# Attention values of a key tile issued as two halves of the queries, one in each step

## What was changed

While maxima are still taken (up to step 233), the value matmuls of a key tile are issued as two halves of the queries: columns 0 to 255 in the even step (`values0`), columns 256 to 511 in the odd step (`values1`), which sits between the odd step's scores and its maxima units. Each half is four matmuls of 256 columns in place of four of 512; the waits stay ahead of the first half, and `pv_done` is given by the second. In the steps after that the values of a tile are still issued in one step, but as two sets of four matmuls of 256 columns. The accumulator's copy moves from the second step of a group to the third, where it already was at the end.

```diff
--- before.py
+++ after.py
@@ -70,11 +70,13 @@
     s, p, g = c % SLOTS_PER_GROUP, c % PERIOD, c // SLOTS_PER_GROUP
     behind = 1 <= g <= NGROUP
     late = int(c > STEPS - LEAD + 1)
-    if behind and s == 1 + late:
+    if behind and s == 2:
         yield "copy_out", g - 1
     if c < STEPS:
         yield "scores", c
-    if 2 <= c <= STEPS + 1 and s % 2 == late:
+    if 2 <= c <= STEPS - LEAD + 1:
+        yield ("values0", "values1")[s % 2], (s // 2 - 1) % KT
+    elif 2 <= c <= STEPS + 1 and s % 2:
         yield "values", (s // 2 - 1) % KT
     if s % 2 and c + LEAD < STEPS:
         yield "max", c + LEAD - 1
@@ -598,7 +600,7 @@
                             pool.wait_ge(misc_free, turn.at())
                             hold(3 + half)
                             pool.tensor_tensor(rows, rows, prj[:, half, :], ALU.add).then_inc(x1_added, 1)
-                        if what == "values":
+                        if what in ("values", "values0"):
                             pv.step()
                         elif what == "set_v":
 
@@ -1217,21 +1219,26 @@
                                 pe.matmul(scores_bank(c, j), k6[0:AROWS, head, kt * P:(kt + 1) * P], q6[0:AROWS, head, :],
                                           start=True, stop=True).then_inc(st_ready, 1)
                                 st.step()
-                        elif what == "values":
-
-                            g = (c - (3 if c > STEPS - LEAD else 1)) // SLOTS_PER_GROUP
-                            if n == 0:
-                                group.step()
-                                pe.wait_ge(v_set, group.at())
-                                if c >= SLOTS_PER_GROUP:
-                                    pe.wait_ge(o_copied, group.at(-1))
-                            pv.step()
-                            pe.wait_ge(exp_done, pv.at() * HG)
-                            for j in range(HG):
-                                mm = pe.matmul(bank(6)[j * 2 * D:(j + 1) * 2 * D, :],
-                                               v_ones[:, n, g % G * HG + j, :], pexp[n % NP][:, j, :],
-                                               start=(n == 0), stop=(n == KT - 1))
-                            mm.then_inc(pv_done, 1)
+                        elif what in ("values", "values0", "values1"):
+
+                            g = (c - (3 if what == "values" else 2)) // SLOTS_PER_GROUP
+                            if what != "values1":
+                                if n == 0:
+                                    group.step()
+                                    pe.wait_ge(v_set, group.at())
+                                    if c >= SLOTS_PER_GROUP:
+                                        pe.wait_ge(o_copied, group.at(-1))
+                                pv.step()
+                                pe.wait_ge(exp_done, pv.at() * HG)
+                            for half in {"values": (0, 1), "values0": (0,), "values1": (1,)}[what]:
+                                at = slice(half * T // 2, (half + 1) * T // 2)
+                                for j in range(HG):
+                                    mm = pe.matmul(bank(6)[j * 2 * D:(j + 1) * 2 * D, at],
+                                                   v_ones[:, n, g % G * HG + j, :], pexp[n % NP][:, j, at],
+                                                   start=(n == 0 and half == 0), stop=(n == KT - 1),
+                                                   skip_group_check=True)
+                            if what != "values0":
+                                mm.then_inc(pv_done, 1)
                         elif what == "turn_out":
                             pe.wait_ge(o_copied, group.at(to_out(c)))
                             take_turn()
```

## What the kernel has to compute

```python
def _L0_xattn_ref(x, context, w_qkv, w_proj, b_proj):
    ...
    qkv = (x @ w_qkv.T).reshape(B, N, 3, H, D).transpose(2, 0, 3, 1, 4)
    q, k, v = (qkv[0], qkv[1], qkv[2])
    ...
    k = jnp.concatenate([extra_k, k], axis=2)
    v = jnp.concatenate([extra_v, v], axis=2)
    attn = jnp.einsum('bhnd,bhmd->bhnm', q * scale, k).astype(jnp.float32)
    attn = jax.nn.softmax(attn, axis=-1).astype(dtype)
    out = jnp.einsum('bhnm,bhmd->bhnd', attn, v)
    out = out.transpose(0, 2, 1, 3).reshape(B, N, C)
    return out @ w_proj.T + b_proj
...
x = x + jnp.tanh(g_xattn[0]) * _L0_xattn_ref(_layernorm(x, axis=-1), ctx_2048, ...)
x = x + jnp.tanh(g_ffn[0]) * _L0_ffn_ref(_layernorm(x, axis=-1), ...)
```

## Baseline

| | |
|---|---|
| time of a run, median of 3 (lowest to highest) | 760.73 us (758.24 to 762.64) |
| span of the profiled execution | 760.0 us |
| TensorE busy | 664.7 us (87%) |
| VectorE busy | 502.8 us (66%) |
| ScalarE busy | 442.6 us (58%) |
| GpSimd busy | 260.2 us (34%) |
| exponentials L742: x512, mean of one | 276.0 us, 596 ns |
| maxima L886: x256, mean of one | 300.9 us, 1219 ns |
| score matmuls L1217: x512, mean of one | 160.3 us, 387 ns |
| maxima score matmuls L1131: x512, mean of one | 136.7 us, 383 ns |
| value matmuls L1231: x1024 records (two passes for each float32 matmul), mean of one | 138.9 us, 615 ns |

### One profiled run, no edit

One profiled execution on the slowest core, in us unless ns is written; L12 is line 12 of the kernel. 1 busy time (PEld: TensorE's weight loads), 2 busy tenths in 40 slices (PEclk: granted clock), 3 DMA queues, 4 the chain that ended last, 5 costly groups with the idle time before them and its releaser, 6 DMA issues.

```text
span 760.0 us, 12556 instructions
## 1 busy us (share of the span) xinstructions
PE 664.7 (87%) x3756; PEld 345.4 (45%) x3756; DVE 502.8 (66%) x770; ACT 442.6 (58%) x790; POOL 260.2 (34%) x300
## 2 busy tenths in 40 slices
PE   0879659999998999999999999996259999999994
PEld 0544212333242223343233333222149988999893
DVE  7588687887878878878878778803424654445640
ACT  1444226777766767766677766686125675455750
POOL 5258760001111270120441020612235444665443
PEclk9989889999999999999999999999569999999998
DMA  8979927443224054403423400103061554454222
GB/s 218 308 139 278 237 83 226 63 64 64 36 30 64 24 124 63 63 17 46 91 78 42 63 1 1 58 26 111 15 214 21 149 160 102 113 150 126 48 24 28
DMA packets 59017, 71.58 MB, mean 94 GB/s; under 512 B 7947, under 2 KB 47988, under 8 KB 58976
## 3 DMA queue, kind: packets, MB, share of 16 engines
q1 hardware_dynamic: 52256, 61.50, 34.7%
q0 software_dynamic: 6720, 9.61, 6.4%
HBM read 47.51 MB, written 24.22 MB: 94 GB/s over the span
## 4 chain that ended last, share of the span: by engine, by line
PE 39%; issue 28%; DVE 13%; POOL 8%; DMA 4%; ACT 3%; SPq 3%; POOLq 0%; DVEq 0%; ACTq 0%
PE ps L1362 12%; PE ps L1374 11%; DVE mx L886 5%; PE ps L1231 4%; PE ps L1217 3%; PE ps L1131 3%; ACT pexp L742 2%; POOL slot_rows L618 2%; PE ps L1181 2%; DMA q<-neg_parts 1%; DVE qk L875 1%; POOL neg_parts L490 1%; DMA q_parts<-parts 1%; DMA ctxk<-ctx_kT 1%; DVE xn L854 1%
## 5 line engine op out<-in xcount | busy, mean ns | idle before, releaser
L886 DVE TENSOR_REDUCE mx<-ps 128x1 f32<-128x1024 f32 x256 | 300.9, 1219 | 69.4 <-PE ps L1131 67.9
L742 ACT ACTIVATE pexp<-ps 128x512 f32<-128x512 f32 x512 | 276.0, 596 | 97.8 <-PE ps L1217 93.1
L1217 PE MATMUL ps<-q,k 99*128 99x512 bf16 x512 | 160.3, 387 | 4.6 <-ACT pexp L742 2.7
L1131 PE MATMUL ps<-k,q 96*128 96x512 bf16 x512 | 136.7, 383 | 17.9 <-DVE mx L886 17.3
L1231 PE MATMUL ps<-pexp,v_ones 128*32 128x512 f32 x1024 | 138.9, 615 | 0.7 <-ACT pexp L742 0.6
L1217 PEld LDWEIGHTS ps<-q,k 99*128 99x128 bf16 x512 | 42.9, 98 | 138.9 <-ACT pexp L742 118.9
L793 ACT ACTIVATE hid<-ps 128x512 f32<-128x512 f32 x64 | 38.4, 599 | 90.4 <-PE ps L1362 84.0
L1131 PEld LDWEIGHTS ps<-k,q 96*128 96x128 bf16 x512 | 47.1, 98 | 89.8 <-DVE mx L886 35.9
L490 POOL TENSOR_TENSOR neg_parts<-neg_m,held_p 16x128 bf16<-16x128 f32 x32 | 12.4, 389 | 206.5 <-ACT neg_m L679 205.2
L478 POOL TENSOR_TENSOR held_p<-held_p 128x1 f32<-128x1 f32 x70 | 28.5, 408 | 137.6 <-ACT prj L679 70.8
L1094 DVE TENSOR_TENSOR hid_lo<-hid,hid_hi 128x512 fp32r<-128x512 f32 x64 | 44.2, 691 | 43.3 <-ACT hid_hi L795 43.3
(11 more groups left out here) (139 smaller groups left out, 773.2 us busy)
## 6 DMA issues: line engine op xcount, KB each, us to landing
w_raw<-w SPq DMA_DIRECT2D x16, 1024.0 KB, 7.3
k<-k_parts SPq DMA_DIRECT2D x96, 128.0 KB, 4.8
q<-q_parts SPq DMA_DIRECT2D x96, 64.0 KB, 4.3
slot_rows<-empty SPq DMA_DIRECT2D x4, 1036.0 KB, 10.8
xe<-slot_rows SPq DMA_DIRECT2D x7, 518.0 KB, 4.5
k_parts<-c_parts SPq DMA_DIRECT2D x12, 256.0 KB, 6.1
q_parts<-parts SPq DMA_DIRECT2D x12, 256.0 KB, 4.3
k_parts<-parts SPq DMA_DIRECT2D x12, 256.0 KB, 4.7
```

Of the source, the lines that this page charges most:

```text
L742: act.activation(buf[:, 2 * pair + j, :], scores_bank(c, j), ACT.Exp).then_inc(exp_done, 1)
L886: dve.reduce_max(mx[:, group % 2, j:j + 1], bank(2 * (u % 2), 2).rearrange("p a t -> p (a t)"), AX_X).then_inc(max_done, 1)
L1131: mm = pe.matmul(bank(2 * (u % 2) + half), q6[0:KROWS, head, qt * P:(qt + 1) * P], k6[0:KROWS, head, half * 512:(half + 1) * 512], start=T ...
L1217: pe.matmul(scores_bank(c, j), k6[0:AROWS, head, kt * P:(kt + 1) * P], q6[0:AROWS, head, :], start=True, stop=True).then_inc(st_ready, 1)
```

## Expected

The prediction took TensorE's in-order queue to set the pace of undisturbed pairs of steps. About 88 pairs at 0.43 us gave 38 us, less some 8 us, for 791 us, range 775 to 806.

## On the chip

Run time went up by 6.3%.

The changed kernel takes 808.50 us (median of 4, 806.15 to 810.36), the kernel before 759.72 us in the same comparison (median of 4): a ratio of 1.0635, 95% interval 1.0606 to 1.0664, so 48.8 us slower. The profiled execution spans 804.5 us against 760.0, and 44.5 us is what the two traces can account for.

A forecast was written before the change was run, and what follows sets the result against it.

The forecast's parts named there:

- a deduction of 8 us: Taken off the loop's 38 us for pairs that VectorE's backlog limits and for the accumulator's copy, which then delays no exponentials.
- the sum: Whole loop: about 88 pairs growing by 0.43 us each, 38 us, less some 8 us; 791 us predicted.
- The pair of steps: TensorE's undisturbed pair, 2.88 us before: second block entry 0.10, half 0.57, score waiting for exponentials; 3.31, growth 0.43 us.
- the estimate behind the 0.57: From value matmul 0.615 less score fill (0.387 - 0.217): two passes stream in about 0.87 of 1.00, a half 0.57.
- The number of pairs that pay: Of VectorE's and TensorE's waits, 150 to 500 us, VectorE's 78 for maxima scores pay; whole loop about 88 pairs, 38 us.
- The other side: Halves without fixed cost, VectorE's backlog limiting most pairs, only the later copy showing: 757 us; faster 0.05, same 0.06.

## Review

### Why the prediction was wrong

**The outcome.** 791 us were forecast, 775 to 806; the kernel took 808.5, so the direction held, but the loss was 48.8 us in place of some 31. Two steps failed: a deduction of 8 us that had nothing behind it, and stalls of TensorE at its loop's jumps back, 8 to 11 us, that the sum did not have. The main cause, about 38 us of it, is that the halves make two values blocks in a pair of steps and leave the even step too short: an undisturbed pair of steps takes 3.33 us in place of 2.88. With the same halves issued one behind the other in one step the pair was 2.88 us again and the kernel took 772.0 us; with TensorE's loop of steps written out as well, it took 763.0 against 762.7 of the kernel before.

**The pair of steps: right.** The prediction composed it from a block of 0.57 us, 0.10 to enter it, and a second score that waits for the end of the even step's exponentials 1.51 us after its first score's start: 3.31 us. The trace shows 0.57, a load of the second score 1.56 us behind the start of the even step's scores, and 3.32 to 3.33. (In the estimate behind the 0.57 a sum slipped: 0.615 less 0.170, twice, is 0.89 and not 0.87 us of streaming, which would have made a half 0.56; it changes nothing that matters.) Both parts are shown by runs. With one maxima unit in each step the wait is gone and the pair is 3.08 us, so 0.24 was the wait. Without halves, but with the steps made unequal by the same move of a maxima unit, the pair is 3.32 us, all by the wait. What stays, 0.20, goes with the second block: 16 matmul records of 256 columns in one block take the same 1.00 us as 8 of 512, so it is neither the columns nor the number of matmuls, but going into the block and out of it once more. The block differs from its neighbours in two things, the 32-column form and the float32 type. The kernel before has float32 matmuls in the full form too, the transposes behind a group; its timeline:

```profile
295.85 1.03 PE L1131 MATMUL ps<-k,q 96*128 96x512 bf16 x4
296.72 0.60 PE L1239 MATMUL ps<-ident,o_t 128*128 128x128 f32 x4
297.15 0.60 PE L1217 MATMUL ps<-q,k 99*128 99x512 bf16 x2
```

The transposes start 0.87 us behind the start of four maxima matmuls of 0.217 each, so going from bf16 to float32 alone costs nothing, and the 32-column form is what is left; no run changed the form by itself. By the Trainium skill, TensorEngine Tiling (Array Packing), section Key Properties, changing the tiling mode drains TensorE; these numbers agree with it.

**The number of pairs that pay: close; the 8 us taken off behind it: wrong.** The prediction took 88 pairs for 38 us from the waits of VectorE, and then took off another 8 us for pairs limited by VectorE's backlog and for the copy. The starts of the accumulator's copies show that of the groups of 8 pairs only the one with the most routing work in each batch gives next to nothing, three groups in all (29.7, 31.2 and 31.2 us before; 30.6, 30.6 and 30.7 after); the plain ones pay 3.3 us. The change cuts the values of 116 pairs, so that is 116 - 24 = 92 pairs at 0.41, 38 us, and with TensorE's loop written out the change costs 800.8 - 762.7 = 38.1 us. So the count of 88 pairs already held what the backlog absorbs, and nothing more was to come off. The copy, moved alone, gave a ratio of 1.0002 (0.9976 to 1.0027): nothing was to be had there.

**What the sum lacked: the loop's own jump.** The prediction priced the 512 extra recorded matmuls and weight loads of a turn of TensorE's loop (64 steps, three turns) at nothing but their streaming. Between the two jumps the trace of before has 1190 of them on TensorE, that of after 1702. At each of the two jumps back TensorE then stands idle, 3.85 and 2.20 us in the changed kernel and 4.04 and 4.32 with both halves in one step, and behind both stalls of the changed kernel the granted clock is 0.50 or 0.51, the 1.2 GHz level, over the next 3.4 us. The kernel before only waits for ScalarE at its jumps, 1.29 and 0.96 us at full clock; the longer stall of TensorE takes the place of this wait. Writing the loop out took the stalls away. In the traces the two groups of 8 pairs with the jumps shrank by 7.4 us together (32.8 and 30.6 to 28.0 and 28.0); the medians fell by 7.7 us (808.5 to 800.8), and by 9.0 us where both halves stood in one step (772.0 to 763.0); against the kernel before in its own comparison the changed kernel lost 48.8 us with the loop and 38.1 without, 10.7 us less. By the Trainium skill, Runtime: NRT & Kernel Launch, section Instruction fetch mechanics, instructions are brought in by DMA in sequence, and a taken branch whose target is no longer held waits for that fetch. The trace agrees: with the smaller turn the instruction queue 8 carried nothing from 275 to 490 us, with the larger one 17 packets in the changed kernel and 20 with both halves in one step, and a stall at each jump.

**The sum as it should have been:** 38 for the pairs and 8 for the jumps, 46 us, some 806 us; with the 10.7 us of the other reckoning it is the measured 48.8. The profiled execution was 44.5 us longer than the one before; the other executions of the changed kernel took up to 4 us more than the profiled one, and why is not shown by any trace here.

**The other side.** That VectorE's backlog would limit most pairs, so that the cut costs nothing, held at most in three groups of the loop and nowhere else. Even there it was not the whole reason: in two of them the kernel before had 3.4 us at a granted clock of 0.50, and the third, at full clock, lost 0.9 us.

### What to carry to other kernels

Where a step's matmuls hide another engine's latency, what counts is the shortest step, not the mean: cutting a block of 1.00 us in two and putting one half into the fuller step took the cover away from 1.5 us of exponentials, and equal steps gave back 28 of the 49 us (780.7 for 808.5). The block in the 32-column form paid its entry and exit each time, 0.20 us here, so cut such a block freely inside, but keep it together. Before adding instructions to a hardware loop, look whether the instruction queue is silent during its turns: if it is, as here at 1190 recorded matmuls and weight loads, a larger turn can end that, as here at 1702, with a stall at every jump.

### What the runs showed of the hardware that was not expected

A turn of 1190 recorded matmuls and weight loads ran with no instruction transfer on queue 8 and, at its jumps, waits for ScalarE alone; one of 1702 fetched throughout and stood 2.2 to 4.3 us at each jump back. Written out without a jump, the instructions of the kernel with both halves in one step were also fetched throughout (14 packets from 275 to 490 us) and cost nothing: 0.9995 (0.9965 to 1.0026) of the kernel before. Stalls of 3.85 and 2.20 us were each followed by 3.4 us or more at a granted clock of about 0.50, in which half a values block took 1.01 us in place of 0.57, so they cost more than their own length. Sixteen value matmul records of 256 columns took as long as eight of 512, 1.00 us, weight loads included, while one more block in a pair of steps cost 0.20 us.
